# Fewer late blocks in the finish of a graph network and mixture-of-experts kernel

**Profiler page.** One profiled execution on the slowest core, in us unless ns is written; L12 is line 12 of the kernel. 1 busy time (PEld: TensorE's weight loads), 2 busy tenths in 40 slices (PEclk: granted clock), 3 DMA queues, 4 the chain that ended last, 5 costly groups with the idle time before them and its releaser, 6 DMA issues. The chain is left out here.

```text
span 2155.1 us, 28177 instructions
## 1 busy us (share of the span) xinstructions
PE 2020.4 (94%) x9449; PEld 1606.9 (75%) x9449; DVE 1283.1 (60%) x2385; ACT 971.9 (45%) x1519; POOL 947.0 (44%) x837
## 2 busy tenths in 40 slices
PE   7999999999999999999989999999799769899984
PEld 6777787777777777777768677677478558788863
DVE  7589878842222222218999988888788742121367
ACT  3211122222222222218999989999744313233352
POOL 0000036555555556408777778878400012222364
PEclk9999999999999999999999999999999969999997
DMA  5322277777777778769789989989666589999775
GB/s 185 103 80 78 81 239 257 262 248 262 258 255 254 252 250 261 241 191 320 257 301 311 320 271 336 348 300 320 243 218 212 175 315 329 292 344 342 233 198 108
DMA packets 158843, 530.74 MB, mean 246 GB/s; under 512 B 32698, under 2 KB 33082, under 8 KB 156506
## 3 DMA queue, kind: packets, MB, share of 16 engines
q1 hardware_dynamic: 83706, 308.63, 41.1%
q0 software_dynamic: 75008, 220.50, 33.3%
HBM read 396.38 MB, written 163.47 MB: 260 GB/s over the span
## 5 line engine op out<-in xcount | busy, mean ns | idle before, releaser
L216 PE MATMUL psum<-w_hi,xnT_hi 128*128 128x512 f32 (+1 forms) x1592 | 420.8, 399 | 10.1 <-issue 5.0
L216 PE MATMUL psum<-w_lo,xnT_hi 128*128 128x512 f32 (+1 forms) x1592 | 419.9, 395 | 0.0
L216 PE MATMUL psum<-w_hi,xnT_lo 128*128 128x512 f32 (+1 forms) x1592 | 413.0, 394 | 0.0
L585 ACT ACTIVATE work<-psum 128x512 f32<-128x512 f32 (+1 forms) x150 | 89.7, 598 | 674.1 <-PE psum L216 674.1
L919 POOL DMA_INDIRECT sorted_rows<-acc x313 | 339.0, 1083 | 116.4 <-issue 83.6
L216 PEld LDWEIGHTS psum<-w_hi,xnT_hi 128*128 128x128 f32 (+1 forms) x1592 | 292.9, 187 | 81.0 <-issue 9.3
L216 PEld LDWEIGHTS psum<-w_lo,xnT_hi 128*128 128x128 f32 (+1 forms) x1592 | 295.7, 186 | 74.4
L216 PEld LDWEIGHTS psum<-w_hi,xnT_lo 128*128 128x128 f32 (+1 forms) x1592 | 294.7, 185 | 71.9
L1035 POOL DMA_INDIRECT w_hi<-y_rows,sort_row x168 | 228.7, 1362 | 64.9 <-issue 39.2
L1035 POOL DMA_INDIRECT w_lo<-y_rows,sort_row x164 | 216.7, 1321 | 61.2 <-issue 42.3
L1120 DVE SCALAR_TENSOR_TENSOR w_hi<-w_hi,sort_recip,y_hi 128x1024 fp32r<-128x1024 f32 x168 | 213.8, 1283 | 38.5 <-ACT y_hi L1081 34.0
(11 more groups left out here) (371 smaller groups left out, 2701.3 us busy)
## 6 DMA issues: line engine op xcount, KB each, us to landing
split_experts<-acc SPq DMA_DIRECT2D x128, 512.0 KB
ring<-split_experts SPq DMA_DIRECT2D x16, 4096.0 KB, 16.1
w_raw<-in_wchunks SPq DMA_DIRECT2D x86, 512.0 KB, 5.2
y_rows<-work SPq DMA_DIRECT2D x144, 256.0 KB, 2.8
acc<-in_wchunks SPq DMA_DIRECT2D x64, 512.0 KB, 5.9
work<-local_rows SPq DMA_DIRECT2D x26, 384.0 KB, 4.3
acc<-in_bias SPq DMA_DIRECT2D x10, 512.0 KB, 5.5
sorted_rows<-acc POOLq DMA_INDIRECT x313, 4.9
```

The costliest lines, as they stand in the source:

```text
L216: i = pe.matmul(to[:rm, :], x_[:, k, m * P:m * P + rm], w_[:, s, k * HALF:(k + 1) * HALF], start=(n == 0), stop=(n == 3 * KD - 1))
L585: act.activation(stage_y[:rows(m), t % 4, :], bank[t % 4][:rows(m), :], ACT.Copy)\
```

**Starting point.**

| what | value |
|---|---|
| profiled execution | 2156.78 us, span 2155.1 us |
| TensorE matmuls | 2020.4 us busy, 94% |
| VectorE / ScalarE / GpSimd | 60% / 45% / 44% |
| TensorE busy, 1650 to 1700 us | 49.10 us, clock 1.00 |
| TensorE busy, 1950 to 2000 us | 50.00 us, DMA share 0.94 |
| TensorE busy, 2050 to 2100 us | 42.50 us |
| TensorE busy, 2100 to 2156 us | 22.30 us |
| last matmul of the second product starts | 2129.0 us |
| ScalarE sum, then square, of one 128x1024 tile | 1028 ns and 1119 ns |
| VectorE centre of one 128x1024 tile | 1282 ns |

**Reference program.**

```python
x1 = x + gnn(layernorm(x), edges, edge_type, ...)      # 1250 rows x 1024
t = layernorm(x1)
logits = t @ Wr.T + br                                 # 8 experts
top_v, top_i = top_k(logits, 2); top_w = softmax(top_v)
h = relu(t @ W1[e].T + b1[e])                          # 512 wide
o = h @ W2[e].T + b2[e]
tgt2 = sum of top_w * o over the row's two experts
out = x1 + layer_norm(t + tgt2) * gamma + beta
```

**Patch.**

`FIRST_LATE` goes from block 19 to block 22, so that five blocks are late instead of eight. `x1` is stored straight into the output and `beta` added to it there; the copy of `x1` into the output is dropped. The ten row tiles of the bulk are loaded in one gap at block 23, ahead of the scatter of block 22, and finished in groups of four, four and two. All five late gathers come after the last scatter, which is that of block 24; the sums of block 25 are added from SBUF, and what block 25 owes to rows of block 26 goes over a matmul with a matrix of equal tokens. Late rows are added into the output instead of written, and a rank column hides the slot of a token that has a later one. The router weights' high and low parts stand side by side, so that two passes of eight matmuls replace three.

```diff
-FIRST_LATE = BLOCKS_T - 8
+FIRST_LATE = BLOCKS_T - 5
...
-        x1_dram = nc.dram_tensor("x1_rows", (N, D), F32, kind="Internal").ap()
...
-                sp.dma_start(x1_dram[at, :], x_s[:rows(m), m % 2, :]).then_inc(x1_stored[m % 2], 16)
+                sp.dma_start(out[at, :], x_s[:rows(m), m % 2, :]).then_inc(x1_stored[m % 2], 16)
...
-                        for w_, x_ in ((wr_hi, opT_hi), (wr_lo, opT_hi), (wr_hi, opT_lo)):
+                        for x_ in (opT_hi, opT_lo):
                             for k in range(KD):
-                                i = pe.matmul(bank[4][:E, 0:rows(m)], w_[:, k, :], x_[:, k, m * P:m * P + rows(m)],
+                                i = pe.matmul(bank[4][:2 * E, 0:rows(m)], wr_pair[:, k, :], x_[:, k, m * P:m * P + rows(m)],
...
+                v.tensor_tensor(not_last[:, 0, :], place[:, 0:TILES], place[:, TILES:COLS], ALU.is_lt)
+                link(v.tensor_tensor(not_last[:, 1, :], place[:, TILES:COLS], place[:, 0:TILES], ALU.is_lt))
+                v.tensor_tensor(hot_weight[:, :, 2, :], hot_high[:, :, :],
+                                not_last[:, :, :].rearrange("p k t -> p (k t)").unsqueeze(2).to_broadcast([P, COLS, LISTS]),
+                                ALU.mult).then_inc(weight_hot, 1)
...
                 for b in range(BLOCKS_T):
                     if b < TILES:
-                        pool.dma_start(x1_dram[b * P:b * P + rows(b), :], beta[0:1, :].to_broadcast([rows(b), D]),
+                        pool.dma_start(out[b * P:b * P + rows(b), :], beta[0:1, :].to_broadcast([rows(b), D]),
                                        accum_op=ALU.add).then_inc(x1_shifted, 16)
-                    if b == TILES:
-                        pool.wait_ge(x1_shifted, 16 * TILES)
-                    if TILES <= b < 2 * TILES:
-                        m = b - TILES
-                        pool.dma_start(out[m * P:m * P + rows(m), :], x1_dram[m * P:m * P + rows(m), :]).then_inc(x1_shifted, 16)
...
+                    if b == FIRST_LATE + 1:
+                        pool.wait_ge(o_added, 16 * FIRST_LATE)
+                        for m in range(TILES):
                             load_bulk(m)
+                        for g in range(3):
+                            pool.wait_ge(bulk_in[g], group_in(g))
+                    if 1 <= b < LAST:
+                        scatter(b - 1)
+                    if b == LAST - 1:
+                        for m in range(4):
                             store_bulk(m)
+                pool.wait_ge(o_added, 16 * (LAST - 1))
+                pool.wait_ge(bulk_stored[0], 64)
+                pool.wait_ge(t_free, BLOCKS_T)
+                for f in range(FIRST_LATE, BLOCKS_T):
+                    gather_sums(f)
+                for m in range(4, TILES):
+                    store_bulk(m)
+                for f in range(FIRST_LATE, BLOCKS_T):
                     place(f)
...
+                for m in range(4, 8):
+                    scale(m)
+                act.wait_ge(t_free, BLOCKS_T)
+                for n, f in ((5, LAST - 4), (6, LAST - 3), (7, LAST - 2)):
+                    late_stats(n, f)
+                for m in (8, 9):
+                    scale(m)
+                for f in range(FIRST_LATE, LAST):
+                    scale_late(f)
...
                 f = LAST - 1
+                v.wait_ge(g_in[2], late_in(2))
                 v.wait_ge(o_read, 2 * LAST)
                 link(v.tensor_tensor(sum_slot(f), sum_slot(f), o_s[:, f % 2, :], ALU.add))
+                moments(sum_slot(f), P, late_column(f))
+                for q in range(2):
+                    v.wait_ge(crossed, q + 2)
+                    i = add_half(sum_slot(LAST), q, bank[6 + q])
+                link(i)
+                v.wait_ge(odd_stats, 3 * ACT_STATS)
+                inverse_std(TILES, TILES + LATE - 1).then_inc(rstd_ready, 1)
+                for f in range(FIRST_LATE, LAST):
+                    centre_late(f).then_inc(centred, 1)
...
+                at = late_column(LAST)
+                moments(sum_slot(LAST), P, at)
+                link(inverse_std(at, at + 1))
+                link(centre_late(LAST))
+                v.tensor_scalar(sum_slot(LAST), sum_slot(LAST), rstd_of[:, at:at + 1], None, ALU.mult).then_inc(late_ready, 1)
```

More of the change, by code:

```diff
@@ L1341, in _ @@
                 for m in range(TILES):
-                    i = transpose(pe, bank[0][:rows(m), m * E:(m + 1) * E], lgT[:, m * P:m * P + rows(m)], E)
+                    i = pe.matmul(bank[0][:rows(m), m * E:(m + 1) * E], lgT[:, m * P:m * P + rows(m)], pair_sum[:, :],
+                                  start=True, stop=True)
                 i.then_inc(lg_rows, 1)
@@ L1365, in _ @@
                         v.wait_ge(wr_done, 1)
[L1366 removed]
+                        v.tensor_tensor(pair_sum[:, :], ident[:2 * E, 0:E], ident[:2 * E, E:2 * E], ALU.add)
+                        v.tensor_tensor(wr_lo, wr_raw[:, :, :], wr_hi.bitcast(F32), ALU.subtract)\
                             .then_inc(wr_done, 1)
@@ L1524, in _ @@
                     rm = rows(c % TILES)
-                    i = pe.matmul(bank[3][:, 0:2 * LISTS], hot_low[:rm, c, :],
+                    i = pe.matmul(bank[3][:, 0:3 * LISTS], hot_low[:rm, c, :],
                                   hot_weight[:rm, c, :, :].rearrange("p h n -> p (h n)"), start=(c == 0), stop=(c == COLS - 1))
@@ L1677, in program @@
             gamma_bc = ssb("gamma_bc", [P, D])
[L1678 to L1682, removed]
+            COLUMNS, ACT_STATS = TILES + LATE, 8
+            aggr_of = ssb("aggr_of", [P, COLUMNS, 2])
+            var_of, recip_of, w_of = (ssb(n, [P, 4]) for n in ("var_of", "recip_of", "w_of"))
+            rstd_of = ssb("rstd_of", [P, COLUMNS])
+            sum_of, shift_of = ssb("sum_of", [P, ACT_STATS]), ssb("shift_of", [P, ACT_STATS])
+            final_at, final_f = ssb("final_at", [P, LATE], I32), ssb("final_f", [P, LATE])
+            token_row = ssb("token_row", [P, 2])
+            shared_r = wr_pair[:, :, :].rearrange("p k e -> p (k e)")
+            shared = shared_r.bitcast(F32)
+            token_diag = w_raw[:, 1, F:F + P]
+            late_ready, crossed = ssem("f_late"), ssem("f_cross")
             t_free = ssem("e_tfree")
@@ L1688, in program @@
             w1_ready, w2_ready, const_in = ssem("e_w1"), ssem("e_w2"), ssem("e_const")
-            b2_zero, b2_in, b2_hi, b2_ready = ssem("e_b2z"), ssem("e_b2in"), ssem("e_b2hi"), ssem("e_b2")
-            bulk_in, bulk_stored = ssem("f_bin"), ssem("f_bst")
-            odd_sums, odd_stats = ssem("f_osum"), ssem("f_ostat")
+            b2_zero, b2_in, b2_ready = ssem("e_b2z"), ssem("e_b2in"), ssem("e_b2")
+            bulk_in, bulk_stored = [ssem(f"f_bin{i}") for i in range(3)], [ssem(f"f_bst{i}") for i in range(2)]
@@ L1692, in program @@
+            odd_stats = ssem("f_ostat")
             centred, rstd_ready, scaled = ssem("f_cent"), ssem("f_rstd"), ssem("f_scaled")
-            g_in, late_x1_in = ([ssem(f"f_{n}{i}") for i in range(2)] for n in ("gin", "lxin"))
-            y_ready, y_placed = ssem("f_y"), ssem("f_yput")
+            g_in = [ssem(f"f_gin{i}") for i in range(3)]
+            y_ready = ssem("f_y")
             block = stage.enter_context(nc.Block(no_gpsimd_drain=True))
             LAST = BLOCKS_T - 1
-            LATE = BLOCKS_T - FIRST_LATE
@@ L1719, in x1_slot, with group, group_in, late_group @@
-            def x1_slot(f):
-                n = slot_no(f)
-                return acc[:, n, :] if n < 2 else t_s[:, n - 2, :]
+            def group(m):
+                return m // 4
+            def group_in(g):
+                return 16 * len(range(4 * g, min(4 * g + 4, TILES)))
+            def late_group(f):
+                return 0 if f < LAST - 2 else 1 if f == LAST - 2 else 2
+            def late_in(g):
+                return 16 if g == 1 else 32
+            def sum_slot(f):
+                return t_s[:, 0, :] if f == LAST else acc[:, f - FIRST_LATE, :]
@@ L1724, in bulk_slot, with late_centred @@
             def bulk_slot(m):
-                return acc[:rows(m), 4 + m % 6, :]
-            def column(m):
-                return 3 * (m // 2) + m % 2
+                return acc[:rows(m), m, :]
             def late_column(f):
-                i = f - FIRST_LATE
-                return 3 * (i + 1) + 2
+                return TILES + f - FIRST_LATE
+            def late_centred(f):
+                return late_column(f) + 1
             def last_hidden(b):
@@ L1807, in place, with load_bulk @@
-                def place(f):
[L1809 to L1813, removed]
+                def load_bulk(m):
+                    pool.dma_start(bulk_slot(m), sum_dram[m * P:m * P + rows(m), :]).then_inc(bulk_in[group(m)], 16)
@@ new lines, in gather_sums @@
+                def gather_sums(f):
+                    pool.indirect_dma_start(sum_slot(f), None, sum_dram, IndirectOffsetOnAxis(ap=row_at[:, f:f + 1], axis=0))\
```

(129 more changed lines are left out.)

158 lines of the change are left out of this document (48 added, 110 removed).

**Effect.** About level: a run takes 0.44% less time than it did.

The kernel after takes 2148.68 us (median of 13 runs, 2143.05 to 2156.92), the kernel before 2161.03 us (13 runs); the ratio of the paired runs is 0.9956 with a 95% interval of 0.9942 to 0.9970, which is 9.5 us of 2161 (6.5 to 12.5). The profiled execution after took 2143.05 us, span 2141.3 us, 13.8 us shorter than the one before.

What follows compares the result with a forecast made beforehand. TensorE was taken to pace the gate and router stage; VectorE, GpSimd and the gathers to share the end. 6.9 - 1 + 5 + 1, about 12 us, took 2161 to 2150 us with some slack lost; range 2140 to 2162.

Steps and rivals of the forecast that it cites:

- The router pass: Gate stage: router logits lose one of three passes of eight matmuls per row tile, giving back about 6.9 us.
- The 1 us charged to the routing stage: Routing stage: the extra column of ones-and-zeros costs about 1 us of VectorE time.
- Half of TensorE's 11.5 us of waits in the late blocks: Late expert blocks: about half of TensorE's 7.5 + 4.0 us of waits for VectorE comes back, 5 us.
- norms threaded through fewer blocks with less work in each: Late blocks: norms threaded through three blocks instead of six, with less late work in each, to give the 5 us.
- The finish: After TensorE's last matmul: stays long, about 25 us behind TensorE against about 26 before, 1 us less.
- when GpSimd gets to its gathers: Finish: GpSimd's gathers, stores and places take some 26 us of issue, beginning about 12 us before TensorE ends.
- Dropping the copy of x1: Copy of x1 into the output: dropping it frees DMA where TensorE was busy all the time, gaining nothing.
- The rival of the forecast: Finish: ten loads hold back a scatter and six stores queue, adding some 20 us, 2172 us; slower by over 0.5%: 0.12.
- The six stores: Finish, in the slower case: six stores that add into memory queue at over 5 us each ahead of the places.

**Why the prediction came out right in the sum and wrong in its terms.**

The forecast was 2150 us with 2140 to 2162 as the range; 2148.68 us was measured, and 9.5 us by the paired ratio where 12 were forecast (the sum of 6.9 - 1 + 5 + 1). That is 0.44% faster, inside the band of within 0.5% that had a chance of 0.38, while 0.50 stood on more. The sum was close by luck: two large errors lay in opposite directions, and a third term was next to empty.

The main cause of the measured outcome is that TensorE got through the last eight blocks 19.3 us sooner (109.0 us instead of 128.3), as VectorE and ScalarE no longer made it wait, and that only about half of this reached the end, as the finish behind TensorE grew by 10.4 us.

- **The router pass, 6.9 us forecast, was wrong.** The removed matmuls were priced well enough (5.7 us less TensorE time in the router's products), but the step left out that the logits of the two halves must be joined. Ten products with a small matrix of ones took 4.33 us at a granted clock of 0.50 where ten transposes had taken 0.77 us. With the router part put alone into the kernel before, the time was 1.0013 of before (0.9995 to 1.0032), and the stage up to the end of the joining was 160.8 us long in both. This term is zero within the noise of the timed runs. The 1 us charged to the routing stage was right: it took 33.3 us instead of 32.4, and 33.2 to 33.4 in the three variants of the kernel after.
- **Half of TensorE's 11.5 us of waits in the late blocks, 5 us forecast, was undersized almost fourfold.** From block 19 to its end TensorE took 109.0 us instead of 128.3, 19.3 us less. Its waits for VectorE add up to 14.5 us, not 11.5 (3.0 us more stand in the last block), and all went. With gaps go stretches of slow products: in the gappy stretch of 2100 to 2110 us the mean granted clock was 0.83, a mix of the full 2.4 GHz and the half clock of 1.2 GHz; after the change it was 1.00 from 2100 us until TensorE was done. Sixteen products behind a gap of 2.36 us took 5.35 us in the last block before, and 3.79 us in the same place after. The page "TensorE: Matmul & The Clock Gate" of the Trainium skill, in "What's actually happening", says that the throttled clock is the default and that activity lifts it; the rows agree, as the slow products stand behind idle times, though not every idle time has them (none behind the one of 2.30 us at 2097.05 us).
- **The reason given for that gain, norms threaded through fewer blocks with less work in each, was only a part of it.** The other part is when the bulk loads land. In both programs the first loads stand a block ahead of their use, behind the landing of a scatter. Before, each pair left GpSimd only about when ScalarE was free to use it (from 0.6 us ahead to 2.6 us behind), and ScalarE, which has the next block's token copies behind those statistics, stood still for 36.4 us in five waits. After, the first load leaves 6.1 us ahead (2055.21 against 2061.3 us), those of the later groups a block or two more, and ScalarE waits 2.7 us. The later start may help too: the scatter that the first loads wait for left 5.5 us after its operand was ready before (2020.80 against 2015.3 us), behind an earlier one that was slow to land, and 0.3 us after (2048.79 against 2048.5 us). No run tells the one gap and the later blocks apart.
- **That late loads hold TensorE is shown; their share of the 19.3 us is not.** With the loads of the kernel after issued in fours in the block that uses them, and nothing left out, ScalarE waited 48.9 us, TensorE 35.4 us, and the kernel took 2173.82 us, 28.5 us more than with the one gap. These loads left later against their use than those of before (over 6 us behind), so this shows that late loads hold TensorE, and is no measure of what the early loads gained over before. A nearer measure is the kernel before with loads of 64 of 1024 columns: TensorE's late blocks were 9.9 us shorter and ScalarE still waited 24.6 us. With VectorE freed of the late tiles instead, in the kernel before, the time did not move (1.0000): one wait of TensorE fell from 7.5 to 0.7 us and another rose from 4.0 to 7.4 us, as ScalarE was as late as ever. With both out TensorE gained 12.1 us. The kernel before with whole loads issued earlier was not run, so the share of the loads in the 19.3 us stays open. "DMA: Bandwidth & Descriptors" of the Trainium skill, under "Rules for kernel authors", advises to issue a DMA early, compute, and wait for it late; the pair of 2.7 and 48.9 us agrees.
- **VectorE's load is a second cause, for TensorE only.** With about one late tile's work (4.1 us) added back to each of the last three blocks after the change, TensorE waited 6.6 us again and ended 9.9 us later, but the kernel was only about 1 us slower, within noise.
- **The finish, forecast 1 us shorter, came out 10.4 us longer.** It runs 36.1 us behind TensorE's end instead of 25.7. Its parts were named: four stores ahead of the gathers, three tiles of sums and squares on ScalarE, places at the end. What was mis-sized is when GpSimd gets to its gathers: forecast about 12 us before TensorE ends, measured 1.9 us after it (2107.06 against 2105.16 us), and from there to the last place it needed 32.7 us, not 26. The late sums reuse the slots of tiles 0 to 3, so GpSimd sat idle for 8.44 us until their stores had landed, and ScalarE for 11.3 us behind it. With those four stores left out the kernel took 2137.06 us, some 9 us less than the kernel after, with TensorE's late blocks as long (108.7 us, 109.0 with the stores) and the finish back at 24.9 us. That takes away the 8.2 us of issuing the stores together with the idle time; the two were not told apart. The chain that ended last has no TensorE row in it: TensorE's gain is used only as far as it brings forward what GpSimd waits for.
- **The finish also lost a piece, which no run separates.** Before, the last scatter left 11.1 us after ScalarE had its operand ready (2130.38 against 2119.28 us), as places, gathers and stores stood ahead of it in GpSimd's order, and the span ended 24.7 us behind it. After, this scatter does not exist, as the last blocks' sums are added in SBUF and over a matmul. What that alone is worth was not measured.
- **Dropping the copy of x1, forecast as nothing, was not tested alone.** From the first token transpose to block 19 the trace after was 1.7 us shorter. Kernels whose code there is that of before differ by 3.7 us in it (249.8 to 253.5 us), so nothing can be read from that.
- **The rival of the forecast, a scatter held back by ten loads and 20 us more finish, came in its first step and not in its cost.** GpSimd did stand still behind the loads for 13.41 us, and the scatter behind them left 12.8 us after its operand was ready (2074.01 against 2061.2 us). But the next two followed 7 us apart each, the last left 2 us after its operand was ready, and TensorE never waited for it. The six stores took GpSimd 1.5 to 2.6 us each, where over 5 us each had been feared.

So the traces split the gain into 19.3 us of TensorE's time in the late blocks less 10.4 us in the finish, 8.9 us. This is bookkeeping along TensorE's end and not a sum of two independent effects, since the end of both kernels hangs on GpSimd; that it is near the 9.5 us of the timed runs is weak support, as for the kernel before with late tiles not normalised and short loads the trace shows 9.1 us less from block 19 on and the timed runs 3.9. What the runs do show is that late loads and VectorE's work can each hold TensorE in the late blocks, and that the four stores ahead of the gathers cost some 9 us of the time.

**What to carry to other kernels.**

When an engine that works in program order has both a side job that waits for a transfer and work that the busiest engine needs, try to issue the transfer a turn ahead; here ten loads at once, a block ahead, left 2.7 us of waits where two or four issued in the turn of their use left 15 to 17 us each time. Two engines that are late in the same step can hide each other: here, taking the load off the one named in the wait list moved the wait to another place and gained nothing. After a gain in the busiest engine, check whether it is still in the chain that ended last; here it was not, and four stores ahead of the gathers, which had to land before their buffers could be used again, cost some 9 us.

**What the runs showed of the hardware that was not expected.**

Loads of 64 columns instead of 1024, a sixteenth of the bytes, took the median time from issue to landing only from 5.4 to 3.3 us, and ScalarE's waits for them from 36.4 to 24.6 us. So more than the bytes made these waits. The kernel with its loads in turn shows the two parts in its wait of 15.41 us: 6.7 us had passed when the first load was issued (2070.46 us), with the DMA engines busy for a share of 0.51, and the rest is the transfer, with a share of 0.71 to 0.99 in each us from 2072 to 2078 us. Late issue and full DMA engines both had a part.

In the kernel before a scatter took a median of 13.9 us from issue to landing between 1870 and 2000 us, with the DMA engines busy for a share of 0.95, and 6.4 us from 2020 us on, with 0.47 from 2020 to 2030 us. So the chain in which each scatter waits for the one before ran at half the pace while the expert weights were being loaded.

Ten joining products, each with 16 rows of input and 8 columns of output, took 4.33 us at a granted clock of 0.50 and 2.34 us at 1.00, in kernels with the same code there. Ten transposes of 8 rows took 0.77 us at 1.00 in the kernel before. Even at the full clock the ten products cost as much as some 27 of the router products that were saved (6.2 us for 72 of them, 86 ns each), with an eighth of their rows: a product's size said little about its cost.
